# Cross-attention kernel: the prelude's weights and first tile split by halves, rows normalised in two groups, queries in three f32r products, and one low part moved later in the loop

## The chip, the cores and the metric

The kernel runs on one core of one Trainium2 chip. The metric is the device time of one execution in microseconds (us), as the median of several runs. Beside it there is one profiled execution with its trace.

## The reference

One perceiver layer in float32. The rows `x` are 16 batches of 64 rows of 512 features, and every batch has a context of 1601 rows of 512.

```python
x = x + xattn(_layernorm(x), ctx, ctx, mask, ...)   # 16 heads of 32
x = x + attn(_layernorm(x), ...)                    # self-attention with a rotation
x = x + ffn(_layernorm(x), ...)                     # ternary weights, quantised rows

query = split_heads(q @ w_q.T + b_q)
key   = split_heads(k @ w_k.T + b_k)
value = split_heads(v @ w_v.T + b_v)
attn  = softmax(query key^T / sqrt(32), masked);  x = attn value;  return x @ w_o.T + b_o
```

The change touches the first of the three lines only: the normalised rows, their queries, and the keys and values of the contexts.

## The kernel before

The program has three stages. The **prelude** loads the weights and the first context, makes half of batch 0's keys and part of its values, normalises the 1024 rows and makes all queries. The **loop** goes over 16 batches in two phases each (`s` = 0 and 1, of 8 heads). In each phase TensorE alternates between attention work and the "fills" of keys and values that are needed a little later, in phase 1 those of the next batch. The **tail** holds the output projection, self-attention and the feed-forward part. There is no planner: every engine's program is written out by hand, and semaphores order the engines.

**Three products.** A float32 value is held as a high part (the f32r copy that ScalarE writes) and a low part (value minus high part, by VectorE). `split_products` (L331) takes four chunks `k` of 128 features and issues three f32r matmuls for each (L335, L336, L337): high by high, high by low, low by high. One fill is 12 matmuls. A context is cut into four tiles of 512, 256, 512 and 322 columns, taken in the order 2, 0, 1, 3. `split` (L479) makes a tile's two parts in two halves; it is line L488 on ScalarE and L491 on VectorE, and the low part is written over the raw tile.

**Fills.** `pe_fill` (L340) waits for both halves of a tile at the first fill that reads it (L343 to L346) and for its PSUM bank to be emptied. The prelude has the 15 fills of phase 1: 0 and 1 are keys of tile 2; 2 and 3 of tile 0; 4 and 6 of tile 1; 8 and 10 of tile 3; 5, 7, 9 and 11 to 14 are values (512 columns each). `empty_fill` (L457) takes them out of PSUM: ScalarE takes fills 0 to 5, 7, 9, 12 and 14, VectorE 6, 8, 10, 11 and 13. Banks bind at fills 8, 10 and 11, which use the same one: 10 starts only after VectorE has emptied 8, and 11 only after it has emptied 10.

**Prelude, queue by queue.** SyncE issues the loads in this order (L1245 to L1258): key weights `w_raw0`, tile 2, three small biases, tiles 0 and 1, value weights `w_raw1`, tile 3, the rows `x_n`, then (once the key weights are split) the query weights into `w_raw0`, and the mask. ScalarE and VectorE split each as it comes (L1294 to L1302, L1353 to L1360). TensorE begins with a wait for `consts_ready` (L1411), which GpSimd sets after it has built the identity (L1270), and for the whole key weights. VectorE empties fill 6, then runs `prepare_rows` (L1332): statistics of all 8 row tiles, a square root on ScalarE (`layernorm_sqrt`, L686), 8 normalisations (L1336); only then it empties fill 8. After the last fill `turn_rows` (L1391) transposes each row tile into one of three PSUM banks, and ScalarE and VectorE in turn copy it to `x_nT` (`empty_pre`, L637). `queries` (L1399) makes 8 banks of queries with 4 plain float32 matmuls each (L1407).

**Loop, phase 1.** TensorE's order (`pe_phase`, L362) is four score blocks with fills 0 to 3, fills 4 and 5, then `turn(0)`, fill 6, `turn(1)`, fill 7, `turn(2)`, fill 8, `turn(3)`, fill 9, and so on. `turn(i)` (L393) transposes the probabilities of head group `i` into four PSUM banks (L406); from `turn(1)` on it waits until ScalarE and VectorE have both laid the turn before out of these banks (`lay`, L494; lines L454 and L455). ScalarE's order there is: exponential 2 (L511), `lay(0)`, exponential 3, `lay(1)` (L523 to L530). VectorE's order is L614 to L621: normalise 0, normalise 1, low part of tile 3 (`split`), `lay(0)`, empty 6, normalise 2 (L577, L579), `lay(1)`, normalise 3, `lay(2)`. Fill 8 is the first that reads tile 3.

Of the kernel before, what the change touches and what calls it, by code (L numbers as in the profile page):

```python
# [33 lines left out]
P = 128  # L34
B, S, D = 16, 64, 512
# [5 lines left out]
KC = D // P  # L41
ROWS = B * S
# [80 lines left out]
def build(nc, x, ctx, mask, xw_q, xb_q, xw_k, xb_k, xw_v, xb_v, xw_o, xb_o,  # L123
          aw_q, ab_q, aw_k, ab_k, aw_v, ab_v, aw_o, ab_o, rot_c, rot_s,
          w_gate, w_up, w_down, out):
    with ExitStack() as whole:
# [203 lines left out]

        def split_products(pe, psum, pairs):  # L331
# [8 lines left out]
        def pe_fill(pe, b, s, n, first=False):  # L340

            kind, j, i = FILLS[s][n]
            if s == 1 and (kind, i) == ("k", 0):  # L343
# [6 lines left out]
            if kind == "k":  # L350
                g = HG * (1 - s) + i
                gs = slice(g * P, (g + 1) * P)
                mm = split_products(pe, PS[:, bank, 0:TILE_COLS[j]], [
                    (wk_hi[:, k, gs], wk_lo[:, k, gs], c_hi[j][:, k, :], c_lo[j][:, k, :]) for k in range(KC)])
# [200 lines left out]
        def dve_phase(dve, b, s, fills, tiles, more):  # L555
# [36 lines left out]
            if s == 0:  # L592
# [44 lines left out]
        def empty_pre(name, eng, f):  # L637
# [606 lines left out]
        def _(sp):  # L1244
            sp.dma_start(w_raw[0][:, :, :], xw_k).then_inc(w_loaded[0], 16)  # L1245
            load_tile(sp, 0, 2)
            for dst, src in ((bk_col, xb_k), (bv_col, xb_v), (bq_col, xb_q)):
# [5 lines left out]
            sp.dma_start(x_n[:, :, :], x.rearrange("(t p) d -> p t d", p=P)).then_inc(x_loaded, 16)  # L1253
            sp.wait_ge(w_lo_ready, 1)
            sp.wait_ge(w_hi_ready, 1)
            sp.dma_start(w_raw[0][:, :, :], xw_q).then_inc(w_loaded[0], 16)
# [25 lines left out]
        def _(act):  # L1282
            def w_high(i, dst):
                act.wait_ge(w_loaded[i], 16)
                act.activation(dst[:, :, :], w_raw[i][:, :, :], ACT.Copy).then_inc(w_hi_ready, 1)
# [14 lines left out]
            split("act", act, -1, 1, first=True)  # L1300
            w_high(1, wv_hi)
# [17 lines left out]
        def _(dve):  # L1319
            def w_low(i, dst, hi):  # L1320
                dve.wait_ge(w_hi_ready, i + 1)
                dve.tensor_tensor(dst[:, :, :], w_raw[i][:, :, :], hi[:, :, :].bitcast(F32),
                                  ALU.subtract).then_inc(w_lo_ready, 1)
# [35 lines left out]
            w_low(1, wv_lo, wv_hi)  # L1359
# [20 lines left out]
        def _(pe):  # L1380
# [103 lines left out]
```

## Time and profile before

| what | value |
|---|---|
| median of 3 runs | 1963.99 us (1962.19 to 1964.77) |
| the profiled execution's own time | 1964.29 us |
| its span, first to last instruction | 1962.5 us |
| TensorE busy | 1879.1 us, 96% of the span |
| VectorE busy | 1026.2 us, 52% |
| ScalarE busy | 745.9 us, 38% |
| prelude, to the first score matmul of the loop | 94.26 us |
| loop, one batch of two phases | about 97.6 us |

An engine is "idle before" an instruction when nothing of it ran; the profile names what ended that idle time. PE is TensorE, DVE VectorE, ACT ScalarE, POOL GpSimd, SPq the queue of SyncE that issues transfers. Matmuls overlap, so the distance between two starts, not the duration, is what one costs. In the chain of waits a matmul's time is such a distance.

### The profile page before, as it was taken

The page shows a single profiled execution, that of the slowest core. Times are in us where ns is not written, and L with a number is a line of the kernel's source. Part 1 is how long each engine was busy: PE and PEld are TensorE (multiplying, and loading weights), DVE is VectorE, ACT ScalarE, POOL GpSimd, SP SyncE. Part 2 cuts the span into 40 slices and gives each one's busy share as a digit, 9 for nine tenths or more (in the row PEclk, how much of TensorE's full clock was granted, in tenths as well). Part 3 has the DMA queues.
Part 4 walks back from the last instruction along what each step waited for, and adds up shares of the span by engine and source line. Part 5 has one row for each costly group of instructions (what it writes and reads, how often), then busy time and mean ns, then how long its engine had stood idle before and what let it go on. Part 6 is the DMA issues. An engine that isn't in the chain of part 4 may idle for free.

```text
span 1962.5 us, 46096 instructions
## 1 busy us (share of the span) xinstructions
PE 1879.1 (96%) x20610; PEld 1367.4 (70%) x20610; DVE 1026.2 (52%) x2432; ACT 745.9 (38%) x1123; POOL 24.7 (1%) x34
## 2 busy tenths in 40 slices
PE   6999999999999999999999999999999988999898
PEld 5577777777777777777777777777777764458343
DVE  4254545454545454545454545454645445545876
ACT  3143434343434343434343434343434322455333
POOL 0000000000000000000000000000000003100000
PEclk9999999999999999999999999999999998995999
DMA  5020202020202020202020202020202023550000
GB/s 191 1 69 2 68 2 68 2 69 1 69 1 69 2 68 2 69 1 69 2 68 2 69 2 69 2 68 2 69 2 68 2 91 144 97 175 11 1 17 28
DMA packets 57973, 88.54 MB, mean 45 GB/s; under 512 B 18992, under 2 KB 35376, under 8 KB 56368
## 3 DMA queue, kind: packets, MB, share of 16 engines
q1 hardware_dynamic: 57776, 85.59, 13.9%
q8 instruction: 163, 2.67, 0.6%
q14 instruction: 34, 0.28, 0.0%
HBM read 81.39 MB, written 4.19 MB: 44 GB/s over the span
## 4 chain that ended last, share of the span: by engine, by line
PE 87%; DVE 7%; ACT 4%; issue 2%; ACTq 0%; POOL 0%; DVEq 0%; POOLq 0%
PE PS L335 21%; PE PS L336 18%; PE PS L337 18%; PE PS L768 6%; PE PS L389 5%; PE PS L406 5%; PE PS L425 5%; ACT prob L511 3%; PE PS L798 2%; PE PS L900 1%; PE PS L1407 1%; DVE c_lo L491 1%; DVE probT L455 1%; DVE prob L579 1%; PE PS L842 1%
## 5 line engine op out<-in xcount | busy, mean ns | idle before, releaser
L335 PE MATMUL PS<-c_hi,wk_hi 128*128 128x512 f32 (+2 forms) x1024 | 375.2, 366 | 16.9 <-POOL ident L1270 12.5
L336 PE MATMUL PS<-c_lo,wk_hi 128*128 128x512 f32 (+2 forms) x1024 | 355.2, 347 | 0.0
L337 PE MATMUL PS<-c_hi,wk_lo 128*128 128x512 f32 (+2 forms) x1024 | 352.0, 344 | 0.0
L335 PE MATMUL PS<-wv_hi,c_hi 128*128 128x512 f32 (+1 forms) x832 | 340.7, 409 | 0.6 <-DVE kT L471 0.6
L336 PE MATMUL PS<-wv_lo,c_hi 128*128 128x512 f32 (+1 forms) x832 | 330.8, 398 | 0.0
L337 PE MATMUL PS<-wv_hi,c_lo 128*128 128x512 f32 (+1 forms) x832 | 326.8, 393 | 0.0
L469 ACT ACTIVATE kT<-PS,bk_col 128x512 f32<-128x512 f32 (+2 forms) x176 | 111.5, 633 | 522.4 <-PE PS L337 522.4
L571 DVE CUSTOM_DVE_ANT_0 prob<-PS,nmask,nmax 128x402 f32<-128x402 f32 x384 | 221.2, 633 | 154.2 <-issue 154.2
L335 PEld LDWEIGHTS PS<-c_hi,wk_hi 128*128 128x128 f32 x1024 | 192.9, 188 | 120.9 <-issue 48.4
L511 ACT ACTIVATE prob<-prob,nmax 128x1608 f32<-128x1608 f32 x128 | 208.4, 1632 | 16.1 <-DVE nmax L571 16.1
L337 PEld LDWEIGHTS PS<-c_hi,wk_lo 128*128 128x128 f32 x1024 | 193.3, 189 | 22.8
L336 PEld LDWEIGHTS PS<-c_lo,wk_hi 128*128 128x128 f32 x1024 | 193.6, 189 | 17.8
L454 ACT ACTIVATE v_sb<-PS 128x512 f32<-128x512 f32 (+1 forms) x128 | 73.0, 596 | 327.9 <-PE PS L337 213.7
L335 PEld LDWEIGHTS PS<-wv_hi,c_hi 128*128 128x128 f32 (+1 forms) x832 | 153.3, 184 | 44.3 <-DVE kT L471 1.0
L337 PEld LDWEIGHTS PS<-wv_hi,c_lo 128*128 128x128 f32 (+1 forms) x832 | 153.3, 184 | 40.8
L336 PEld LDWEIGHTS PS<-wv_lo,c_hi 128*128 128x128 f32 (+1 forms) x832 | 153.4, 184 | 33.5
L406 PEld LDWEIGHTS PS<-ident,prob 64*128 64x128 f32 x3328 | 116.6, 142 | 67.1 <-issue 50.8
L491 DVE TENSOR_TENSOR c_lo<-c_raw,c_hi 128x1024 fp32r<-128x1024 f32 (+2 forms) x128 | 121.0, 987 | 76.5 <-ACT c_hi L488 76.5
L454 ACT ACTIVATE probT<-PS 128x512 f32<-128x512 f32 (+1 forms) x256 | 118.1, 513 | 104.8 <-PE PS L406 103.4
L406 PE MATMUL PS<-ident,prob 64*128 64x64 f32 x3328 | 133.8, 229 | 25.0 <-DVE probT L455 19.3
L455 DVE COPY probT<-PS 128x512 f32<-128x512 f32 (+1 forms) x256 | 139.0, 585 | 32.6 <-PE PS L406 30.8
L455 DVE COPY v_sb<-PS 128x512 f32<-128x512 f32 x80 | 55.2, 691 | 189.9 <-PE PS L337 189.9
(157 smaller groups left out, 1754.5 us busy)
## 6 DMA issues: line engine op xcount, KB each, us to landing
c_raw<-in_ctx SPq DMA_DIRECT2D x32, 1024.0 KB, 5.3
c_raw<-in_ctx SPq DMA_DIRECT2D x16, 644.0 KB, 4.6
c_raw<-in_ctx SPq DMA_DIRECT2D x16, 512.0 KB, 4.4
raw<-in_w_gate SPq DMA_DIRECT2D x1, 4096.0 KB, 14.4
raw<-in_w_up SPq DMA_DIRECT2D x1, 4096.0 KB, 22.8
raw<-in_w_down SPq DMA_DIRECT2D x1, 4096.0 KB, 13.8
x_n<-in_x SPq DMA_DIRECT2D x1, 2048.0 KB, 17.1
x_res<-in_x SPq DMA_DIRECT2D x1, 2048.0 KB, 8.5
```

Source lines behind the costliest of these rows:

```text
L335: pe.matmul(psum, lh, rh, start=(i == 0), stop=False)
L336: pe.matmul(psum, lh, rl, start=False, stop=False)
L337: last = pe.matmul(psum, ll, rh, start=False, stop=(i == n - 1))
L389: mm = pe.matmul(PS[S * h:S * h + S, i, 0:SW], q_now[rows, s, h, :], kT[rows, HG * s + h, n * SW:(n + 1) * SW], start=True, stop=True)
L406: mm = pe.transpose(PS[:, 2 * part + h, at:at + S], prob[i][rows, c * P:(c + 1) * P], ident[rows, rows])
L454: return eng.activation(dst, src, ACT.Copy)
L455: return eng.tensor_copy(dst, src)
L469: ins = eng.activation(dst, src, ACT.Identity, bias=bk_col[:, g:g + 1])
L491: eng.tensor_tensor(c_lo[j][:, ks, :], c_raw[j][:, ks, :], hi.bitcast(F32), ALU.subtract).then_inc(lo_ready, 1)
L511: act.activation(prob[i][:, 0:S2W], prob[i][:, 0:S2W], ACT.Exp, scale=-1.0, bias=nmax[:, i, SB - 1:SB], accum_out=rsum[:, i:i + 1]).then_i ...
L571: dve.tensor_tensor_reduce(prob[i][:, keys_of], PS[:, i, 0:SW], nmask[:, keys_of], 1.0, nmax[:, i, n - 1:n] if n else BIG, ALU.add, ALU.mi ...
L768: mm = pe.matmul(psum, lhs(k), rhs(k), start=(k == 0), stop=(k == KC - 1))
```

## The change

The first two loads are cut into halves of two chunks each (`w_first`, `c_first` are new semaphores), and TensorE starts its first fill when the first halves have been split; `consts_ready` is waited for before `turn_rows` instead. Rows are normalised in two groups of four tiles, with VectorE's empties 8, 10 and 11 between the steps. The rows get a high part (ScalarE, from PSUM) and a low part (VectorE, from PSUM), kept as `[P, RT, KC, P]`; the query weights are split as well (the high part over `w_raw1`, the low part in place), and a query bank is 12 f32r matmuls instead of 4 float32 ones. In the loop's phase 1 VectorE makes tile 3's low part after `lay(1)` and runs normalise 2 before empty 6.

```diff
+        x_lo = Area(x_n_at).put("x_lo", [P, RT, KC, P], F32R)
+        wq_lo, wq_hi = (Area(at).put(n, [P, KC, D], F32R) for n, at in zip(("wq_lo", "wq_hi"), w_raw_at))
-        x_nT = rest.put("x_nT", [P, KC, ROWS])
+        x_hi = rest.put("x_hi", [P, RT, KC, P], F32R)
...
-        pre_ring = Ring([0, 1, 2], ["act" if n % 2 == 0 else "dve" for n in range(len(PRE_FILLS))])
+        pre_ring = Ring([0, 1, 2], ["dve" if f[0] == "x" or f[2] else "act" for f in PRE_FILLS])
...
 def split_products(pe, psum, pairs, ready=None):
...
+                if ready:
+                    ready(i)
...
             else:
+                lay("dve", dve, b, s, 0)
+                normalise(2)
+                empty(6)
+                lay("dve", dve, b, s, 1)
                 if tiles:
                     split("dve", dve, b, 3)
-                lay("dve", dve, b, s, 0)
-                empty(6)
-                normalise(2)
-                lay("dve", dve, b, s, 1)
                 normalise(3)
...
-                ins = copy(name, eng, x_nT[:, :, t * P:(t + 1) * P], src.rearrange("p (k c) -> p k c", k=KC))
+                eng.wait_ge(x_hi_ready, t + 1)
+                ins = eng.tensor_tensor(x_lo[:, t, :, :], src.rearrange("p (k c) -> p k c", k=KC),
+                                        x_hi[:, t, :, :].bitcast(F32), ALU.subtract)
...
         def _(sp):
-            sp.dma_start(w_raw[0][:, :, :], xw_k).then_inc(w_loaded[0], 16)
-            load_tile(sp, 0, 2)
+            sp.dma_start(w_raw[0][:, 0:2, :], xw_k[:, 0:2, :]).then_inc(w_first, 16)
+            sp.dma_start(c_raw[2][:, 0:2, :], ctx[0, :, 0:2, cols]).then_inc(c_first, 16)
+            sp.dma_start(w_raw[0][:, 2:4, :], xw_k[:, 2:4, :]).then_inc(w_loaded[0], 16)
+            sp.dma_start(c_raw[2][:, 2:4, :], ctx[0, :, 2:4, cols]).then_inc(c_loaded[2], 16)
...
         def _(act):
-            w_high(0, wk_hi)
-            split("act", act, -1, 2, first=True)
+            for ks, w_there, c_there in ((slice(0, 2), w_first, c_first), (slice(2, 4), w_loaded[0], c_loaded[2])):
+                act.wait_ge(w_there, 16)
+                act.activation(wk_hi[:, ks, :], w_raw[0][:, ks, :], ACT.Copy).then_inc(w_hi_ready, 1)
+                act.wait_ge(c_there, 16)
+                act.activation(c_hi[2][:, ks, :], c_raw[2][:, ks, :], ACT.Copy).then_inc(hi_ready, 1)
...
             for n in range(2, 6):
                 empty(n)
-            layernorm_sqrt(act, range(RT), rt_, ln_step, ln_sqrt)
-            for n in range(6, NF[1]):
+            act.wait_ge(w_lo_ready, 3)
+            w_high(0, 32, wq_hi)
+            empty(7)
+            layernorm_sqrt(act, GROUPS[0], rt_, ln_step, ln_sqrt)
+            empty(9)
+            layernorm_sqrt(act, GROUPS[1], rt_, ln_step, ln_sqrt)
+            for n in range(10, NF[1]):
                 empty(n)
-            xq(*PRE_FILLS)
+            for t in range(RT):
+                n = pre_at[("x", t, 0)]
+                act.wait_ge(pre_filled, n + 1)
+                act.activation(x_hi[:, t, :, :], PS[:, pre_ring.bank(n), :].rearrange("p (k c) -> p k c", k=KC),
+                               ACT.Copy).then_inc(x_hi_ready, 1)
+            xq(*PRE_FILLS[RT:])
...
         def _(dve):
             empty(6)
-            prepare_rows()
-            for n in range(7, NF[1]):
-                empty(n)
+            row_stats(GROUPS[0])
+            empty(8)
+            normalise_rows(GROUPS[0])
+            empty(10)
+            row_stats(GROUPS[1])
+            empty(11)
+            normalise_rows(GROUPS[1])
+            w_low(0, 4, wq_lo, wq_hi)
+            empty(13)
             prepare_mask()
...
         def _(pe):
-                    for k in range(KC):
-                        mm = pe.matmul(PS[:, bank, :], w_raw[0][:, k, g * P:(g + 1) * P],
-                                       x_nT[:, k, h * BANK:(h + 1) * BANK], start=(k == 0), stop=(k == KC - 1))
+                    if g == 0:
+                        m = pre_at[("x", GROUPS[h][-1], 0)]
+                        pe.wait_ge(pre_emptied[pre_ring.engines[m]], pre_ring.emptied(m))
+                    mm = split_products(pe, PS[:, bank, :].rearrange("p (t c) -> p t c", c=P), [
+                        (wq_hi[:, k, gs], wq_lo[:, k, gs], x_hi[:, ts, k, :], x_lo[:, ts, k, :]) for k in range(KC)])
...
-            pe.wait_ge(consts_ready, 1)
-            pe.wait_ge(w_hi_ready, 1)
-            pe.wait_ge(w_lo_ready, 1)
-            fills(0, 4)
+            pe_fill(pe, -1, 1, 0, first=True, part_ready=half_there)
+            fills(1, 4)
...
+            pe.wait_ge(consts_ready, 1)
             turn_rows()
```

`half_there(k)` waits, at k = 0 and k = 2, until 1 (then 2) of the halves of `wk_hi`, `wk_lo`, `c_hi2` and `c_lo2` are done.

## Rows read from the trace of the kernel before

**Rows 1.** The page: span, and the engines' busy time.

```profile
span 1962.5 us, 46096 instructions
PE 1879.1 (96%) x20610; PEld 1367.4 (70%) x20610; DVE 1026.2 (52%) x2432; ACT 745.9 (38%) x1123; POOL 24.7 (1%) x34
```

**Rows 2.** Who TensorE waited for: us in total, times, longest us.

```profile
PE PS L406 <- DVE probT L455: 19.3, 17, 1.5
PE PS L335 <- POOL ident L1270: 12.5, 1, 12.5
...
PE PS L335 <- DVE kT L471: 5.1, 2, 4.4
```

**Rows 3.** Timeline of the opening: start us, us, engine line op out<-in, idle before.

```profile
5.55 1.91 ACT L1285 ACTIVATE wk_hi<-w_raw 128x2048 fp32r<-128x2048 f32 x1 [3.55 <-DMA w_raw<-in_xw_k]
...
8.48 2.00 ACT L488 ACTIVATE c_hi<-c_raw 128x1024 fp32r<-128x1024 f32 x2 [1.02 <-DMA c_raw<-in_ctx]
9.70 2.35 DVE L491 TENSOR_TENSOR c_lo<-c_raw,c_hi 128x1024 fp32r<-128x1024 f32 x2
...
12.31 2.01 ACT L488 ACTIVATE c_hi<-c_raw 128x1024 fp32r<-128x1024 f32 x2 [1.82 <-DMA c_raw<-in_ctx]
...
13.40 2.36 DVE L491 TENSOR_TENSOR c_lo<-c_raw,c_hi 128x1024 fp32r<-128x1024 f32 x2 [1.26 <-ACT c_hi L488]
```

**Rows 4.** DMA issues: transfer, engine, count, KB each, us to landing.

```profile
w_raw<-in_xw_q SPq DMA_DIRECT2D x1, 1024.0 KB, 17.9
```

**Rows 5.** Chain of waits, prelude: start us, us, what (a matmul's step).

```profile
13.69 0.43 PE PS L337
...
59.66 0.24 PE PS L337
...
64.64 27.72 PE PS L1407 x64
```

**Rows 6.** Timeline of the prelude's fills: TensorE, ScalarE, VectorE.

```profile
26.91 0.40 PE L335 MATMUL PS<-wv_hi,c_hi 128*128 128x512 f32 x1
...
30.52 1.28 ACT L690 ACT_TABLE_LOAD   x1
...
31.71 4.83 DVE L666 BATCH_NORM_STATS2 stat<-x_n 128x6 f32<-128x512 f32 x8
...
38.79 3.74 DVE L1336 TENSOR_SCALAR x_n<-x_n,mv,rt 128x512 f32<-128x512 f32 x8
...
43.05 0.41 PE L335 MATMUL PS<-c_hi,wk_hi 128*128 128x322 f32 x1 [4.43 <-DVE kT L471]
...
46.68 0.79 PE L335 MATMUL PS<-wv_hi,c_hi 128*128 128x512 f32 x1 [0.65 <-DVE kT L471]
```

**Rows 7.** Stretches: window, length, busy PE, PEld, DVE, ACT, POOL (count), clock, DMA.

```profile
46.70:50.70 4.00, 4.00 (x10) 3.14 (x11) 0.00 (x0) 0.00 (x0) 0.00 (x0) 0.51 0.00 0
57.76:61.02 3.26, 3.26 (x22) 2.35 (x20) 3.15 (x5) 1.08 (x2) 0.00 (x0) 1.00 0.00 0
```

**Rows 8.** Timeline of the row turn: TensorE, ScalarE, VectorE.

```profile
59.74 4.03 PE L1396 MATMUL PS<-ident,x_n 128*128 128x128 f32 x32
...
62.45 0.60 ACT L454 ACTIVATE x_nT<-PS 128x512 f32<-128x512 f32 x1 [0.61 <-PE PS L1396]
...
62.89 0.69 DVE L455 COPY x_nT<-PS 128x512 f32<-128x512 f32 x1 [0.44 <-PE PS L1396]
```

**Rows 9.** Timeline of phase 1 of batch 1 in the loop: three engines.

```profile
260.06 1.56 DVE L491 TENSOR_TENSOR c_lo<-c_raw,c_hi 128x644 fp32r<-128x644 f32 x2
...
260.73 0.91 ACT L454 ACTIVATE probT<-PS 128x512 f32<-128x512 f32 x2
...
261.54 1.08 DVE L455 COPY probT<-PS 128x512 f32<-128x512 f32 x2
...
262.76 1.03 PE L406 MATMUL PS<-ident,prob 64*128 64x64 f32 x26 [1.11 <-DVE probT L455]
...
267.67 0.42 PE L335 MATMUL PS<-c_hi,wk_hi 128*128 128x322 f32 x1
```

More of the change, by code:

```diff
@@ L254, in build @@
         w_loaded = [sem(f"w_loaded{i}") for i in range(2)]
+        w_first, c_first = sem("w_first"), sem("c_first")
+        x_hi_ready = sem("x_hi_ready")
         x_loaded = sem("x_loaded")
@@ L328, in per_batch, with split_products @@
             return b * n + value
-        def split_products(pe, psum, pairs):
+        def split_products(pe, psum, pairs, ready=None):
             n = len(pairs)
             for i, (lh, ll, rh, rl) in enumerate(pairs):
+                if ready:
+                    ready(i)
                 pe.matmul(psum, lh, rh, start=(i == 0), stop=False)
@@ L338, in split_products, with pe_fill @@
             return last
-        def pe_fill(pe, b, s, n, first=False):
+        def pe_fill(pe, b, s, n, first=False, part_ready=None):
             kind, j, i = FILLS[s][n]
-            if s == 1 and (kind, i) == ("k", 0):
+            if s == 1 and (kind, i) == ("k", 0) and not part_ready:
                 ready = 2 * TILE_ORDER.index(j) + 2
@@ L353, in pe_fill @@
                 mm = split_products(pe, PS[:, bank, 0:TILE_COLS[j]], [
-                    (wk_hi[:, k, gs], wk_lo[:, k, gs], c_hi[j][:, k, :], c_lo[j][:, k, :]) for k in range(KC)])
+                    (wk_hi[:, k, gs], wk_lo[:, k, gs], c_hi[j][:, k, :], c_lo[j][:, k, :]) for k in range(KC)], part_ready)
             else:
@@ L1253, in _ @@
             sp.dma_start(x_n[:, :, :], x.rearrange("(t p) d -> p t d", p=P)).then_inc(x_loaded, 16)
-            sp.wait_ge(w_lo_ready, 1)
-            sp.wait_ge(w_hi_ready, 1)
+            sp.wait_ge(w_lo_ready, 2)
+            sp.wait_ge(w_hi_ready, 2)
             sp.dma_start(w_raw[0][:, :, :], xw_q).then_inc(w_loaded[0], 16)
@@ L1282, in _, with w_high @@
         def _(act):
-            def w_high(i, dst):
-                act.wait_ge(w_loaded[i], 16)
+            def w_high(i, count, dst):
+                act.wait_ge(w_loaded[i], count)
                 act.activation(dst[:, :, :], w_raw[i][:, :, :], ACT.Copy).then_inc(w_hi_ready, 1)
@@ L1300, in _ @@
             split("act", act, -1, 1, first=True)
-            w_high(1, wv_hi)
+            w_high(1, 16, wv_hi)
             split("act", act, -1, 3, first=True)
@@ L1319, in _, with w_low @@
         def _(dve):
-            def w_low(i, dst, hi):
-                dve.wait_ge(w_hi_ready, i + 1)
+            def w_low(i, count, dst, hi):
+                dve.wait_ge(w_hi_ready, count)
                 dve.tensor_tensor(dst[:, :, :], w_raw[i][:, :, :], hi[:, :, :].bitcast(F32),
@@ L1330, in xq, with row_stats, normalise_rows @@
                     empty_pre("dve", dve, f)
-            def prepare_rows():
-                layernorm_stats(dve, range(RT), lambda t: dve.wait_ge(x_loaded, 16), x_n, stat, mv, rt_,
+            def row_stats(tiles):
+                layernorm_stats(dve, tiles, lambda t: dve.wait_ge(x_loaded, 16), x_n, stat, mv, rt_,
                                 ln_step, ln_sqrt)
-                for t in range(RT):
+            def normalise_rows(tiles):
+                for t in tiles:
                     dve.tensor_scalar(x_n[:, t, :], x_n[:, t, :], mv[:, t, 0:1], rt_[4][:, t:t + 1],
@@ L1351, in prepare_mask @@
                 dve.tensor_scalar(any_rep[:, :], any_rep[:, :], any_key[:, 0:1], None, ALU.mult).then_inc(capped, 1)
-            w_low(0, wk_lo, wk_hi)
-            split("dve", dve, -1, 2, first=True)
+            for half in range(2):
+                ks = slice(2 * half, 2 * half + 2)
+                dve.wait_ge(w_hi_ready, half + 1)
+                dve.tensor_tensor(wk_lo[:, ks, :], w_raw[0][:, ks, :], wk_hi[:, ks, :].bitcast(F32),
+                                  ALU.subtract).then_inc(w_lo_ready, 1)
+                dve.wait_ge(hi_ready, half + 1)
+                dve.tensor_tensor(c_lo[2][:, ks, :], c_raw[2][:, ks, :], c_hi[2][:, ks, :].bitcast(F32),
+                                  ALU.subtract).then_inc(lo_ready, 1)
             dve.wait_ge(small_loaded, 48)
@@ L1358, in _ @@
             split("dve", dve, -1, 1, first=True)
[L1359 removed]
+            w_low(1, 3, wv_lo, wv_hi)
             split("dve", dve, -1, 3, first=True)
             empty(6)
[L1362 to L1364 removed]
+            row_stats(GROUPS[0])
[7 more added lines that the diff above has]
+            empty(13)
             prepare_mask()
@@ L1402, in queries, with half_there @@
                     if (g, h) == (0, 0):
-                        pe.wait_ge(w_loaded[0], 32)
-                        for m in (RT - 2, RT - 1):
-                            pe.wait_ge(pre_emptied[pre_ring.engines[m]], pre_ring.emptied(m))
-                    for k in range(KC):
-                        mm = pe.matmul(PS[:, bank, :], w_raw[0][:, k, g * P:(g + 1) * P],
-                                       x_nT[:, k, h * BANK:(h + 1) * BANK], start=(k == 0), stop=(k == KC - 1))
-                    mm.then_inc(pre_filled, 1)
-            pe.wait_ge(consts_ready, 1)
-            pe.wait_ge(w_hi_ready, 1)
-            pe.wait_ge(w_lo_ready, 1)
-            fills(0, 4)
-            pe.wait_ge(w_hi_ready, 2)
-            pe.wait_ge(w_lo_ready, 2)
-            fills(5, NF[1] - 1)
+                        pe.wait_ge(w_hi_ready, 4)
+                        pe.wait_ge(w_lo_ready, 4)
+                    if g == 0:
+                        m = pre_at[("x", GROUPS[h][-1], 0)]
+                        pe.wait_ge(pre_emptied[pre_ring.engines[m]], pre_ring.emptied(m))
+                    gs, ts = slice(g * P, (g + 1) * P), slice(GROUPS[h][0], GROUPS[h][-1] + 1)
+                    mm = split_products(pe, PS[:, bank, :].rearrange("p (t c) -> p t c", c=P), [
+                        (wq_hi[:, k, gs], wq_lo[:, k, gs], x_hi[:, ts, k, :], x_lo[:, ts, k, :]) for k in range(KC)])
+                    mm.then_inc(pre_filled, 1)
+            def half_there(k):
+                if k % 2 == 0:
+                    for ready in (w_hi_ready, hi_ready, w_lo_ready, lo_ready):
+                        pe.wait_ge(ready, k // 2 + 1)
+            pe_fill(pe, -1, 1, 0, first=True, part_ready=half_there)
+            fills(1, 4)
+            pe.wait_ge(w_hi_ready, 3)
+            pe.wait_ge(w_lo_ready, 3)
+            fills(5, NF[1] - 1)
+            pe.wait_ge(consts_ready, 1)
             turn_rows()
```

3 lines of the change are left out of this document (added).

## Prediction

> **What bounds the kernel now.** I begin with the page's engine line: TensorE is busy for 1879.1 of 1962.5 us [rows 1], so the time is TensorE's work plus its holes, and another engine matters only where it makes a hole. The view of waits then lists the holes [rows 2]. Three concern this change: 12.5 us before the first matmul, 5.1 us in the prelude ended by VectorE's `kT`, and 19.3 us in 17 waits of the turns (L406) for VectorE's `lay`. I read these places in the timeline. The profiled execution took 1964.29 us, 1.8 us more than its span; the median of the runs is 0.3 us lower. I count against the profiled execution.
>
> **Opening.** The key weights land at 5.55 and tile 2 at 8.48, each ending an idle stretch of ScalarE [rows 3]: 2.93 us for 1024 KB. A half should thus land about 1.47 us before its whole, the transfers following each other in order: weights 4.1 and 7.0, tile 5.5 and 8.5. A half's high part takes 1.00 us (2.00 for two) and a low part 1.18 (2.35 for two) [rows 3]. Estimated: weights high 5.1, low 6.3; tile high 6.5, low 7.7. TensorE starts at about 7.8 rather than 12.5. `consts_ready`, now waited for after the fills, is hidden by some 40 us of them.
>
> The first matmuls are 0.43 us apart, the later ones 0.24 [rows 5]: half speed at first. Six of them last to 10.4, the second halves are split by 10.7 (8.5 + 1.0 + 1.2), and fill 0 ends near 13, fill 1 near 15.6. There the gain is capped: fill 2 needs tile 0, whose transfer ends an idle stretch of ScalarE at 12.31 and whose low part is ready at 13.40 + 2.36 = 15.76 [rows 3]. The change doesn't move that; the queue carries the same bytes before it. From 15.9 on, fills 2 and 3 take 2.8 each (12 steps of 0.232, the 0.24 before rounding) and fill 4, half as wide, 1.4, so fill 5 starts at 22.9 against 26.91 [rows 6]: **4.0 us gained**. Two more issues on SyncE hide behind a queue that is already full of bytes.
>
> Here the Trainium skill speaks against halves. "DMA: Bandwidth & Descriptors", section "Rules for kernel authors", wants 1 MiB or more per transfer, and its "Anatomy of one DMA" gives a fixed 2 us for each transfer on GpSimd's path. Were that paid in series, two more transfers would delay tile 0 by an estimated 4 us and cancel this gain. The trace shows neither such a gap between two whole transfers nor a halved load.
>
> **The stall in the fills.** Before, VectorE runs 8 statistics (4.83 us), the small steps and 8 normalisations (3.74 us) without a break, so fill 10 waits 4.43 us for fill 8's bank [rows 6]. After that TensorE runs at 1.2 GHz: granted clock 0.51, with 10 matmuls in 4.00 us [rows 7]. From 26.91 to the first row transpose at 59.74 [rows 6, 8] are 32.8 us. The ten fills 5 to 14 need, at full speed, 7 value fills of 2.79, one of 1.40 and two of 1.79 (12 steps of 0.149 for 322 columns): 24.5, plus the 0.65 us wait of fill 11 [rows 6], which stays as VectorE can empty fill 10 only after it. So 7.6 us can go: 4.43 of hole and 3.2 of slow clock.
>
> Is the cover real? In the new order fill 6 ends at 27.1 and VectorE empties it by 27.6; 4 statistics take 2.4, to 30.0. Between statistics and normalisation lay 2.25 us of small steps (36.54 to 38.79 [rows 6]); I put 0.6 ahead of the root, to 30.6, and 1.1 behind it. The square root waits longer: ScalarE first makes the query weights' high part (1.91 us, as for the key weights [rows 3]), which land at about 27.7 (17.9 us after their issue [rows 4]), then empties fill 7, ready at 29.9, loads its table (1.28 [rows 6]) and takes the root at 32.0. VectorE's small steps then last to 33.1, and fill 8's bank is free at 33.7. Fill 10 wants it at 34.4, so 0.7 us is to spare. The second group's work falls beside fills 11 to 14, which need no bank from VectorE. **7.6 us gained**, and the fills end near 48.1.
>
> **Row turn.** Before: 59.74 to 64.64, 4.9 us, two engines sharing 8 copies [rows 5, 8]. Now each tile passes ScalarE (0.60) and then VectorE (0.69, a copy from PSUM [rows 8]; the subtraction from PSUM is taken as the same). VectorE still has the second normalisation to do, to 43.7, the query weights' low part (2.3, as for a tile as large [rows 3]), fill 13 (0.7) and the mask (3.3 us long before [rows 7]), and is free at about 50.0. From there it needs 0.67 per tile; the first query bank is the sixth tile's, so queries start at about 54.1: 6.0 us after the fills. **1.1 us lost.**
>
> **Queries.** 32 float32 matmuls take 27.72 us [rows 5], 0.866 each. The new ones are 96 of 0.232: 22.3. **5.4 us gained.** No row shows an f32r moving operand in four pieces; bounds are 0.232 (contiguous f32r) and 0.866 (float32). I take the low one, as each piece is still 128 contiguous columns.
>
> **Loop.** VectorE puts 1.56 us of tile 3's low part before `lay(0)`, and `turn(1)` starts at 262.76, 0.14 after that `lay` ends (261.54 + 1.08) [rows 9]. Without it VectorE's `lay(0)` runs from 260.06 to 261.14. What is late next is ScalarE's `lay(0)`, 260.73 + 0.91 = 261.64 [rows 9]; it follows exponential 2 and doesn't move. With the same 0.14, `turn(1)` starts at 261.78: 0.98 us gained of the 1.11. The 19.3 us of [rows 2] hold 15 of these, one in phase 1 of each batch but the last, and two elsewhere that stay. **15 × 0.98 = 14.7 us.** The low part then runs after `lay(1)`, from about 263.7 to 265.2, and fill 8, its first reader, starts at 266.7 (267.67 less the gain): 1.5 us to spare. Normalise 3, queued behind it, ends at 266.4, and `turn(3)` wants it at 268.6.
>
> **Sum.** 4.0 + 7.6 − 1.1 + 5.4 = 15.9 in the prelude, 14.7 in the loop: 30.6. 1964.29 − 30.6 = 1933.7 for the profiled execution, **1933.4** for the median.
>
> **Rivals.**
> - *Slower.* The segmented f32r operand runs at the float32 pace. 96 × 0.866 = 83.1 instead of 22.3: 60.8 us later, 1994. The other parts give 25.2 us, so the sign turns where one matmul costs (27.7 + 25.2) / 96 = 0.55 us. Nothing in the trace excludes it. Chance 0.03.
> - *The clock falls in the row turn.* The transposes now leave holes, and queries begin at 1.2 GHz; at the stall that cost 3.2 us, so 1937. Against it: after 4.03 us of nothing but transposes [rows 8] the queries ran at their steady 0.433 us per record (27.72 / 64 [rows 5]). Chance 0.12. The Trainium skill, "TensorE: Matmul & The Clock Gate", section "Part 4: PE-mode transpose", says that transposes don't count as activity for the clock; by that rule this case would be likelier.
> - *The opening gains nothing.* The halves land together, or push tile 0 back: 4.0 us less, 1937. Chance 0.10.
> - *The stall moves.* If the query weights land more than 0.7 us later than assumed, fill 10 waits again; a wait of 1 to 4 us with a slow clock behind it gives 1935 to 1941. Chance 0.10.
> - *The change doesn't do what it says in the loop.* `turn(1)` stays where it is, or fill 8 waits as long for the low part: 14.7 us less, 1948. The 1.5 us in hand speak against it. Chance 0.07.
> - The forecast has the remaining 0.58.
>
> **Numbers.** A measurement of this kernel can tell 0.2%, about 4 us, from no change. All cases but the first are faster by more: 0.96 faster, 0.01 same, 0.03 slower. The range leaves out the first and the loop rival. Its upper end takes the stall's worst, 1941, and 1 us for small shifts; its lower end adds the 0.13 × 15 = 2.0 us if ScalarE doesn't bind, and 3 us if the row turn costs nothing more and fill 2 starts early: 1928 to 1942.
>
> **What would show it.** Right: the first matmul near 7.8 and fill 5 near 22.9; no wait of TensorE over 1 us between 16 and 48, and no granted clock below 1.00 there; 96 query matmuls at 0.232; 15 waits of L406 gone, with `turn(1)` right behind ScalarE's L454; the loop's first score matmul near 78.4 instead of 94.3. Wrong: a wait of L335 for `c_lo` at fill 8 or for `kT` at fill 10, query steps above 0.25, a granted clock of about 0.5 after the turn, or a first matmul later than 9.

## The result and the profile after

The changed kernel takes 1931.42 us in the median of 4 runs (1930.15 to 1932.42), the kernel before 1964.38 us (1962.19 to 1969.91): a ratio of 0.9829, with a 95% interval of 0.9810 to 0.9847. The forecast was 1933.4 within 1928 to 1942. The profiled execution took 1932.42 us, its span is 1930.6 us: 31.9 us shorter than the span before [rows 1], where the sum said 30.6.

The page after, and TensorE's waits over the whole span (us in total, times, longest us). Line numbers are those of the changed kernel: L343 to L345 are the three products, L414 the turns, L1436 the row transposes, L433 the weighing of the values, L397 the scores.

```profile
span 1930.6 us, 46185 instructions
PE 1869.6 (97%) x20631; PEld 1373.6 (71%) x20642; DVE 1031.2 (53%) x2444; ACT 748.8 (39%) x1130; POOL 24.7 (1%) x34
```

```profile
PE PS L343 <- DVE c_lo L1387: 9.0, 2, 8.2
...
PE PS L414 <- DVE probT L463: 1.7, 2, 1.0
...
PE PS L1436 <- DVE x_lo L654: 1.2, 2, 1.0
...
PE PS L343 <- DVE kT L479: 0.6, 1, 0.6
```

Against [rows 2]: the 19.3 us in 17 waits of the turns are 1.7 in 2, the 12.5 us of the opening are 9.0, and of the 5.1 us for `kT` only the 0.6 of fill 11 is left. TensorE's busy time fell by 9.5 us (1879.1 to 1869.6), about what the faster queries (5.9) and the slow clock behind the stall (3.2) make together; the other 22.4 us are holes that went.

The same places of both timelines show where the 31.9 us come from. A row gives the start of the event in the trace, in us from the span's start.

| event | before | forecast | after | gained since the row above: forecast, measured |
|---|---|---|---|---|
| first matmul | 12.47 | 7.8 | 8.19 | |
| fill 5 starts | 26.91 | 22.9 | 23.11 | 4.0, 3.80 |
| first row transpose | 59.74 | 48.1 | 48.55 | 7.6, 7.39 |
| first query matmul | 64.64 | 54.1 | 54.31 | -1.1, -0.86 |
| first score matmul of the loop | 94.26 | 78.4 | 77.84 | 5.4, 6.09 |
| last batch's phase 1 starts | 1606.43 | | 1575.31 | 14.7, 14.70 |
| end of the span | 1962.5 | | 1930.6 | 0, 0.78 |

The opening in the timeline after, ScalarE, VectorE and TensorE:

```profile
4.08 1.06 ACT L1309 ACTIVATE wk_hi<-w_raw 128x1024 fp32r<-128x1024 f32 x1 [2.08 <-DMA w_raw<-in_xw_k]
...
5.73 1.06 ACT L1311 ACTIVATE c_hi<-c_raw 128x1024 fp32r<-128x1024 f32 x1 [0.59 <-DMA c_raw<-in_ctx]
...
6.82 1.23 DVE L1387 TENSOR_TENSOR c_lo<-c_raw,c_hi 128x1024 fp32r<-128x1024 f32 x1 [0.43 <-ACT c_hi L1311]
...
8.19 0.77 PE L343 MATMUL PS<-c_hi,wk_hi 128*128 128x512 f32 x1 [8.19 <-DVE c_lo L1387]
...
9.44 1.06 ACT L1311 ACTIVATE c_hi<-c_raw 128x1024 fp32r<-128x1024 f32 x1 [0.28 <-DMA c_raw<-in_ctx]
...
11.90 0.47 PE L343 MATMUL PS<-c_hi,wk_hi 128*128 128x512 f32 x1 [0.80 <-DVE c_lo L1387]
...
12.49 2.01 ACT L496 ACTIVATE c_hi<-c_raw 128x1024 fp32r<-128x1024 f32 x2 [2.00 <-DMA c_raw<-in_ctx]
...
13.58 2.36 DVE L499 TENSOR_TENSOR c_lo<-c_raw,c_hi 128x1024 fp32r<-128x1024 f32 x2 [1.75 <-ACT c_hi L496]
...
15.92 0.40 PE L345 MATMUL PS<-c_hi,wk_lo 128*128 128x512 f32 x1
16.16 0.40 PE L343 MATMUL PS<-c_hi,wk_hi 128*128 128x512 f32 x1
```

The first halves land one behind the other, at 4.08 and 5.73 (forecast 4.1 and 5.5), and 8.19 is the end of the chain that the sum laid out. The last half lands at 9.44, 0.96 later than the whole tile did [rows 3], so fill 0 has a hole of 0.80 us. Tile 0 lands only 0.18 later, at 12.49, and its low part is done at 15.94 (13.58 + 2.36). The last two lines are the end of fill 1 and the start of fill 2: 0.24 apart, an ordinary step.

The fills and the row turn after (timeline), then busy times by stretch (window, its length, TensorE, its weight loads, VectorE, ScalarE and GpSimd, granted clock, DMA):

```profile
30.91 1.28 ACT L700 ACT_TABLE_LOAD   x1
...
33.48 0.55 DVE L479 TENSOR_SCALAR kT<-PS,bk_col 128x322 f32<-128x322 f32 x1
33.95 1.91 DVE L1364 TENSOR_SCALAR x_n<-x_n,mv,rt 128x512 f32<-128x512 f32 x4
...
37.26 0.50 PE L343 MATMUL PS<-wv_hi,c_hi 128*128 128x512 f32 x1 [0.64 <-DVE kT L479]
...
50.23 1.89 DVE L654 TENSOR_TENSOR x_lo<-PS,x_hi 128x512 fp32r<-128x512 f32 x3
...
50.98 1.85 PE L1436 MATMUL PS<-ident,x_n 128*128 128x128 f32 x12 [0.95 <-DVE x_lo L654]
...
53.12 1.26 PE L1436 MATMUL PS<-ident,x_n 128*128 128x128 f32 x8 [0.29 <-DVE x_lo L654]
...
55.11 0.39 PE L343 MATMUL PS<-x_hi,wq_hi 128*128 128x512 f32 x1
...
55.79 0.39 PE L343 MATMUL PS<-x_hi,wq_hi 128*128 128x512 f32 x1
```

```profile
23.11:48.55 25.44, 24.80 (x122) 20.09 (x121) 18.58 (x45) 6.49 (x9) 0.00 (x0) 1.00 0.23 65
48.55:54.31 5.76, 4.52 (x33) 3.33 (x31) 5.24 (x9) 4.34 (x8) 0.00 (x0) 1.00 0.01 1
54.31:77.84 23.53, 22.41 (x99) 18.27 (x99) 4.59 (x7) 3.67 (x7) 0.37 (x4) 1.00 0.00 1
```

Fill 8 is out of its bank at 34.0 (forecast 33.7), in time for fill 10, and no stretch has the 0.51 of [rows 7]. In the row turn TensorE waits twice for VectorE's low part, as expected, and the granted clock stays at 1.00. The last two lines are three query matmuls apart: 0.68 us, 0.227 each.

Phase 1 of batch 1 in the loop after, VectorE, ScalarE, TensorE; it answers to [rows 9]:

```profile
242.43 1.08 DVE L463 COPY probT<-PS 128x512 f32<-128x512 f32 x2
...
243.11 0.91 ACT L462 ACTIVATE probT<-PS 128x512 f32<-128x512 f32 x2
...
244.12 1.03 PE L414 MATMUL PS<-ident,prob 64*128 64x64 f32 x26
...
245.99 1.56 DVE L499 TENSOR_TENSOR c_lo<-c_raw,c_hi 128x644 fp32r<-128x644 f32 x2
...
249.01 0.42 PE L343 MATMUL PS<-c_hi,wk_hi 128*128 128x322 f32 x1
```

VectorE's `lay(0)` is done at 243.51; `turn(1)` starts at 244.12, 0.10 after ScalarE's `lay(0)` ends (243.11 + 0.91). The low part ends at 247.55, 1.46 us before fill 8 reads it.

### The profile page after: what moved, and what is told of

Its sections match the earlier page's. It is cut to its first block, busy times and chain, and to the rows that moved or that the text cites. A ratio compares the mean times of both kernels' runs of the same rounds, so it can differ in the third digit from the quotient of the medians.

```text
span 1930.6 us, 46185 instructions
## 1 busy us (share of the span) xinstructions
PE 1869.6 (97%) x20631; PEld 1373.6 (71%) x20642; DVE 1031.2 (53%) x2444; ACT 748.8 (39%) x1130; POOL 24.7 (1%) x34
## 4 chain that ended last, share of the span: by engine, by line
PE 92%; DVE 4%; ACT 1%; issue 1%; DMA 0%; SPq 0%; ACTq 0%; DVEq 0%
PE PS L343 23%; PE PS L344 20%; PE PS L345 20%; PE PS L414 6%; PE PS L778 6%; PE PS L397 6%; PE PS L433 5%; PE PS L808 2%; PE PS L910 1%; PE PS L852 1%; PE PS L837 1%; PE PS L825 1%; ACT prob L519 0%; DMA c_raw<-in_ctx 0%; DVE raw L1044 0%
## 5 line engine op out<-in xcount | busy, mean ns | idle before, releaser
L343 PE MATMUL PS<-c_hi,wk_hi 128*128 128x512 f32 (+2 forms) x1024 | 374.5, 366 | 9.0 <-DVE c_lo L1387 9.0
L345 PE MATMUL PS<-c_hi,wk_lo 128*128 128x512 f32 (+2 forms) x1024 | 351.4, 343 | 0.0
L343 PE MATMUL PS<-wv_hi,c_hi 128*128 128x512 f32 (+1 forms) x832 | 339.8, 408 | 0.6 <-DVE kT L479 0.6
L345 PE MATMUL PS<-wv_hi,c_lo 128*128 128x512 f32 (+1 forms) x832 | 326.2, 392 | 0.0
L343 PEld LDWEIGHTS PS<-c_hi,wk_hi 128*128 128x128 f32 x1024 | 192.3, 188 | 113.2 <-issue 58.2
L345 PEld LDWEIGHTS PS<-c_hi,wk_lo 128*128 128x128 f32 x1024 | 192.8, 188 | 23.2 <-issue 0.4
L343 PEld LDWEIGHTS PS<-wv_hi,c_hi 128*128 128x128 f32 (+1 forms) x832 | 152.7, 184 | 44.0 <-DVE kT L479 0.9
L345 PEld LDWEIGHTS PS<-wv_hi,c_lo 128*128 128x128 f32 (+1 forms) x832 | 152.9, 184 | 40.6
L414 PEld LDWEIGHTS PS<-ident,prob 64*128 64x128 f32 x3328 | 116.6, 142 | 50.9 <-issue 40.1
L414 PE MATMUL PS<-ident,prob 64*128 64x64 f32 x3328 | 133.8, 229 | 8.8 <-DVE prob L587 3.9
## 6 DMA issues: line engine op xcount, KB each, us to landing
raw<-in_w_up SPq DMA_DIRECT2D x1, 4096.0 KB, 23.1
```

What stands on the lines that cost most here:

```text
L414: mm = pe.transpose(PS[:, 2 * part + h, at:at + S], prob[i][rows, c * P:(c + 1) * P], ident[rows, rows])
```

## The experiments

Each kernel differs from the one before or from the changed one by one edit. Ratios are to the kernel before, measured on the same chip. Beside the ratio, an experiment is read from its trace: the start of the loop, the distance from `turn(0)` to `turn(1)` in phase 1 (3.75 before, 2.73 after, the same in all 15 batches within 0.01) and the length of phase 1 (50.64 before, 49.62 after).

**The loop's part alone.**

```diff
 (before, dve_phase, s == 1)
-                if tiles:
-                    split("dve", dve, b, 3)
                 lay("dve", dve, b, s, 0)
-                empty(6)
                 normalise(2)
+                empty(6)
                 lay("dve", dve, b, s, 1)
+                if tiles:
+                    split("dve", dve, b, 3)
                 normalise(3)
```

> The kernel before with the loop's part alone (VectorE's low part of tile 3 after lay(1), normalise 2 ahead of empty 6). Theory (the loop's gain is TensorE's wait for VectorE's lay(0), and it stands by itself): turn(0) to turn(1) in phase 1 falls from 3.75 to 2.73 us in 15 batches, 15 x 1.02 = 15.3 us less in the loop, the prelude unchanged with the loop's first score matmul at 94.3; about 1949 us. Rival (part of the gain was lent by the earlier loop start): under 10 us less, with the turns still 3 us or more apart.

Measured: 1950.51 us, ratio 0.9918 (0.9900 to 0.9935). The turns are 2.73 us apart in all 15 batches, and the 15 phases take 744.29 us together instead of 759.55: 15.26 less. TensorE's waits for VectorE's `lay`, over the whole span:

```profile
PE PS L406 <- DVE probT L455: 2.4, 2, 1.4
```

Phase 1 is shorter by just what the first turn gained, 1.02 us. So the second move of the edit, normalise 2 ahead of empty 6, both behind `lay(0)`, shows no gain of its own; no run separates the two moves. The loop began at 95.6, 1.3 us later than expected: fill 5 started 0.7 late, as the clock rose later in the opening (first full step at 18.05, 16.48 before), and 0.6 came in at the stall, where the granted clock was already 0.50 in the hole. The profiled execution was the slowest of the four (1955.57): after the start of the last batch's phase 1, behind all the turns that the edit shortens, it took 4.0 us more than the profile before.

**The prelude's parts alone** (the changed kernel with the loop order of before).

```diff
 (after, dve_phase, s == 1)
+                if tiles:
+                    split("dve", dve, b, 3)
                 lay("dve", dve, b, s, 0)
-                normalise(2)
                 empty(6)
+                normalise(2)
                 lay("dve", dve, b, s, 1)
-                if tiles:
-                    split("dve", dve, b, 3)
                 normalise(3)
```

> The changed kernel with the loop's order of before. Theory (the two halves of the gain are independent): loop starts at 77.8 as in the changed kernel, turn(0) to turn(1) is 3.75 again, 16 waits of L414 for VectorE come back; about 1947 us. Rival (a loop that starts earlier also runs earlier into its transfers): the loop from its first score matmul to the last batch's second phase differs from the 1512 us of before by more than 3 us.

Measured: 1947.44 us, ratio 0.9899 (0.9884 to 0.9913). The loop starts at 78.84 and lasts 1512.18 us, as before the change (1512.17); the turns are 3.75 apart again. The start is 1.0 us later than expected, as the opening was slow for longer (fill 5 at 24.07). TensorE's waits in its loop:

```profile
PE PS L414 <- DVE probT L463: 17.7, 16, 1.1
```

So the two halves of the gain stand apart.

**The opening alone.**

```diff
 (before)
-            sp.dma_start(w_raw[0][:, :, :], xw_k).then_inc(w_loaded[0], 16)
-            load_tile(sp, 0, 2)
+            sp.dma_start(w_raw[0][:, 0:2, :], xw_k[:, 0:2, :]).then_inc(w_first, 16)
+            sp.dma_start(c_raw[2][:, 0:2, :], ctx[0, :, 0:2, cols]).then_inc(c_first, 16)
+            sp.dma_start(w_raw[0][:, 2:4, :], xw_k[:, 2:4, :]).then_inc(w_loaded[0], 16)
+            sp.dma_start(c_raw[2][:, 2:4, :], ctx[0, :, 2:4, cols]).then_inc(c_loaded[2], 16)
...
-            pe.wait_ge(consts_ready, 1)
...
-            fills(0, 4)
+            pe_fill(pe, -1, 1, 0, first=True, part_ready=half_there)
+            fills(1, 4)
...
+            pe.wait_ge(consts_ready, 1)
             turn_rows()
```

> The kernel before with the halved first loads and the later wait for the identity alone. Theory (the stall at fill 10 hangs on fill 6 through VectorE's queue, so it moves along): first matmul at 8.2, fill 5 at 23.1 instead of 26.9, the 4.4 us wait for fill 8's bank unchanged, loop start at 90.5; 3.8 us less, about 1960.5. Rival (the statistics hang on the landing of the rows): the wait at fill 10 grows to about 8 us and nothing is gained.

Measured: 1961.64 us, ratio 0.9969 (0.9957 to 0.9981). First matmul at 8.62, fill 5 at 23.80, loop start at 91.57: 2.69 us gained, not 3.8. In its timeline the stall has moved along with its size unchanged, but fill 10 behind it is slow. Below the timeline, two stretches with their granted clock (third number from the end): the end of the hole in this kernel, and the first matmuls behind the hole in the kernel before:

```profile
39.94 0.64 PE L338 MATMUL PS<-c_hi,wk_hi 128*128 128x322 f32 x1 [4.42 <-DVE kT L474]
...
44.17 0.80 PE L338 MATMUL PS<-wv_hi,c_hi 128*128 128x512 f32 x1 [0.65 <-DVE kT L474]
```

```profile
37.60:39.90 2.30, 0.00 (x0) 0.00 (x0) 2.28 (x5) 0.00 (x0) 0.00 (x0) 0.50 0.00 0
```

```profile
43.05:43.80 0.75, 0.75 (x5) 0.75 (x6) 0.00 (x0) 0.00 (x0) 0.00 (x0) 1.00 0.00 0
```

From fill 10 to fill 11 it is 4.23 us; in [rows 6] it was 3.63 (43.05 to 46.68). Here the clock had fallen inside the hole, before only behind it. Of these 0.6 us 0.2 came back behind fill 11: from fill 5 to the first transpose it is 33.25 us for 32.83. The other 0.7 of the missing 1.1 us lie in the opening: fill 5 at 23.80 and not 23.1, with full step only from 13.84. The theory holds for the stall, and the rival falls.

**Two groups of rows alone.**

```diff
 (before)
-            prepare_rows()
-            for n in range(7, NF[1]):
-                empty(n)
+            row_stats(GROUPS[0])
+            empty(8)
+            normalise_rows(GROUPS[0])
+            empty(10)
+            row_stats(GROUPS[1])
+            empty(11)
+            normalise_rows(GROUPS[1])
+            empty(13)
```

ScalarE's two roots stand after its empties 7 and 9 there, as in the changed kernel.

> The kernel before with rows normalised in two groups and VectorE's empties between them, alone. Theory: the 4.4 us wait and the 3.2 us of half clock go together, 7.6 us less, loop start near 86.7, granted clock 1.00 from 16.7 on; about 1957. Rival (the square root behind ScalarE's fill 7 is late): a wait of 1 us or more for fill 8's bank stays, and with it some matmuls 0.43 us apart.

Measured: 1958.09 us, ratio 0.9955 (0.9938 to 0.9972); loop start 87.17. Fill 5 came 0.73 us later than before, at 27.64, and the ten fills from there took 25.43 us instead of 32.83: 7.40 less. They run without a stall and at full clock:

```profile
27.64:53.07 25.43, 24.78 (x123) 20.08 (x121) 16.57 (x44) 4.57 (x8) 0.00 (x0) 1.00 0.01 2
```

**The queries alone.** The edits of the diff at `x_lo`, `x_hi`, `wq_hi`, `wq_lo` and `queries`, with the query weights split at the places that they have in the changed kernel.

```diff
 (before, queries)
-                    for k in range(KC):
-                        mm = pe.matmul(PS[:, bank, :], w_raw[0][:, k, g * P:(g + 1) * P],
-                                       x_nT[:, k, h * BANK:(h + 1) * BANK], start=(k == 0), stop=(k == KC - 1))
+                    mm = split_products(pe, PS[:, bank, :].rearrange("p (t c) -> p t c", c=P), [
+                        (wq_hi[:, k, gs], wq_lo[:, k, gs], x_hi[:, ts, k, :], x_lo[:, ts, k, :]) for k in range(KC)])
```

> The kernel before with the split rows, split query weights and three f32r products for the queries alone. Theory: 96 matmuls 0.227 us apart take 21.8 us instead of 27.7, and the row turn, each tile passing two engines, takes about 0.8 to 1.2 us longer; 5 us less, loop start near 89.3, about 1959.5. Rival (the splitting of the query weights sits on the path): the wait for fill 8's bank grows by the 1.9 us of ScalarE's high part and the gain falls to 3 us or less.

Measured: 1960.22 us, ratio 0.9976 (0.9963 to 0.9990). Loop start 89.07, 5.19 us earlier; the row turn takes 5.89 us (4.90 before), from the first query matmul to the loop it is 23.54 (29.62 before), and the stall at fill 10 keeps its size:

```profile
PE PS L340 <- DVE kT L476: 5.1, 2, 4.4
```

The three parts of the prelude give 2.69 + 7.09 + 5.19 = 14.97 us by their loop starts, and 16.42 together. Of the missing 1.45, 1.37 lie before fill 5, which started 3.11 earlier, 0.73 later and 0.05 earlier in the three, and 3.80 earlier in the changed kernel. From fill 5 to the loop the three add up to 12.54, against 12.62. So the parts do add up, and what is missing is the opening, which varies from profile to profile.

**Only the wait for the identity moved.**

```diff
 (before)
-            pe.wait_ge(consts_ready, 1)
             pe.wait_ge(w_hi_ready, 1)
...
             fills(5, NF[1] - 1)
+            pe.wait_ge(consts_ready, 1)
             turn_rows()
```

> The kernel before with nothing but the wait for the identity moved behind the fills. Theory (the loads and the splits set the start, the identity only ends last): first matmul at 12.1 instead of 12.47, ended by VectorE's low part of tile 2; 0.4 us less, not to be told from none. Rival (the identity itself was the cause of the 12.5 us hole): the first matmul comes before 11.

Measured: 1966.16 us in one run, fill 5 at 27.09. The first matmul is now ended by the low part, at nearly the same time:

```profile
12.42 0.76 PE L335 MATMUL PS<-c_hi,wk_hi 128*128 128x512 f32 x1 [12.42 <-DVE c_lo L491]
```

The releaser that [rows 2] names for the 12.5 us hole was the last of two that ended together. Taking it away alone gives nothing; the gain comes from the halves.

**The mask prepared later.**

```diff
 (after)
-            prepare_mask()
-            xq(*PRE_FILLS)
+            xq(*PRE_FILLS[:RT])
+            prepare_mask()
+            xq(*PRE_FILLS[RT:])
```

> The changed kernel with VectorE's preparation of the mask put between the rows' low parts and the queries' empties. Theory (the mask's 3.3 us end 0.4 us after the first row tile is ready for VectorE): the first low part of the rows starts at about 49.9 instead of 50.23, queries start 0.3 us earlier. Rival (the chain TensorE, ScalarE, VectorE over three banks is the bound): the first low part starts earlier but queries start as before.

Measured in one run (1934.61 us): the first low part starts 1.38 us after the first row transpose instead of 1.68, but the queries start 5.66 after it instead of 5.76. The expectation of 0.3 us is missed: most of it is lost again, so the row turn is mainly the chain over three banks, not the mask.

**The rows' high part contiguous.**

```diff
 (after)
-        x_hi = rest.put("x_hi", [P, RT, KC, P], F32R)
+        x_hi = rest.put("x_hi", [P, KC, RT, P], F32R)
...
-                        (wq_hi[:, k, gs], wq_lo[:, k, gs], x_hi[:, ts, k, :], x_lo[:, ts, k, :]) for k in range(KC)])
+                        (wq_hi[:, k, gs], wq_lo[:, k, gs], x_hi[:, k, ts, :], x_lo[:, ts, k, :]) for k in range(KC)])
```

> The changed kernel with the rows' high part kept so that the 512 columns of a query matmul are contiguous; the low part still lies in four pieces. Theory (pieces of 128 columns cost nothing): all three products stay 0.227 us apart, like those of the changed kernel. Rival (the pieces are what makes the queries' matmuls 0.227 and not the 0.232 of the fills): two of three products take 0.232, query banks 2.77 us instead of 2.72.

Measured in one run (1934.17 us): 23.55 us from the first query matmul to the loop, against 23.53. Pieces of 128 columns in the high part, which two of the three products read, cost nothing; the low part stayed in pieces. This run also shows the opening's other face; in the changed kernel's profile the step was 0.30 and then 0.23 from 11.90 on, here it falls to that only near 17:

```profile
8.20 0.76 PE L343 MATMUL PS<-c_hi,wk_hi 128*128 128x512 f32 x1 [8.20 <-DVE c_lo L1387]
...
12.09 0.77 PE L343 MATMUL PS<-c_hi,wk_hi 128*128 128x512 f32 x1 [0.99 <-DVE c_lo L1387]
...
16.49 0.63 PE L344 MATMUL PS<-c_lo,wk_hi 128*128 128x512 f32 x1
16.91 0.43 PE L345 MATMUL PS<-c_hi,wk_lo 128*128 128x512 f32 x1
17.18 0.40 PE L343 MATMUL PS<-c_hi,wk_hi 128*128 128x512 f32 x1
17.41 0.40 PE L344 MATMUL PS<-c_lo,wk_hi 128*128 128x512 f32 x1
```

Fill 5 starts at 25.55 here, 2.4 us later than in the changed kernel's profile. The kernel with the late mask had it at 25.70.

**Three variants of the changed kernel, beside the changed kernel itself.** First, fill 4 emptied later:

```diff
 (after, act_phase)
             raise_exp(1)
-            empty(4)
+            if s == 0:
+                empty(4)
             raise_exp(2)
             if s == 1:
                 lay("act", act, b, s, 0)
+                empty(4)
             raise_exp(3)
```

> The changed kernel with ScalarE emptying fill 4 after lay(0) instead of between exponentials 1 and 2, in the loop's phase 1. Theory (what ends last before turn(1) is now ScalarE's lay(0), 0.16 us after TensorE is free): turn(0) to turn(1) falls from 2.73 to 2.57, phase 1 from 49.62 to 49.46, 15 x 0.16 = 2.4 us less than the changed kernel. Rival (TensorE itself is the bound there): phase 1 stays at 49.62.

Measured: 1929.58 us (1927.4 to 1932.84), ratio 0.9816 (0.9801 to 0.9831). The turns are 2.57 apart, and the 15 phases take 741.74 us, 2.54 less than the changed kernel's 744.28. ScalarE's `lay(0)` and `turn(1)`, now no longer tied:

```profile
242.93 0.90 ACT L462 ACTIVATE probT<-PS 128x512 f32<-128x512 f32 x2
...
244.13 1.03 PE L414 MATMUL PS<-ident,prob 64*128 64x64 f32 x26
```

That `lay` ends at 243.83, 0.3 us ahead of the turn: ScalarE was what ended last in the changed kernel, as the prediction's loop part says.

Second, matmuls on ones until the data are there:

```diff
 (after)
+            pe.wait_ge(ones_ready, 1)
+            for _ in range(17):
+                pe.matmul(PS[:, 0, 0:P], any_rep[:, :], any_rep[:, :], start=True, stop=True)
             pe_fill(pe, -1, 1, 0, first=True, part_ready=half_there)
```

GpSimd fills the tile of ones first there.

> The changed kernel with 17 float32 matmuls of 128 columns on a tile of ones ahead of the first fill; their result is not used. Theory (where the clock rises in the opening depends on TensorE's work before it; from 8.2 on it is slow for 3.3 to 8.7 us and the hole between the two halves can keep it slow): all real matmuls of fill 0 are 0.23 us apart, fill 2 waits for tile 0's low part, fill 5 starts at 23.1 whatever the run; 0 to 2.6 us less than the changed kernel. Rival (the hole of 1 us resets it all the same): the matmuls after the hole are 0.43 us apart and fill 5 starts at 24 or later.

Measured: 1932.36 us (1930.8 to 1935.67), ratio 0.9830 (0.9815 to 0.9845). The opening does what the theory says: fill 0 runs at full step from its first matmul, over a longer hole too, and fill 5 starts at 23.30.

```profile
0.98 6.13 PE L1460 MATMUL PS<-any_rep 128*128 128x128 f32 x34 [0.98 <-POOL any_rep L1281]
8.42 0.47 PE L343 MATMUL PS<-c_hi,wk_hi 128*128 128x512 f32 x1 [1.31 <-DVE c_lo L1387]
8.72 0.39 PE L344 MATMUL PS<-c_lo,wk_hi 128*128 128x512 f32 x1
...
11.68 0.47 PE L343 MATMUL PS<-c_hi,wk_hi 128*128 128x512 f32 x1 [1.64 <-DVE c_lo L1387]
11.99 0.39 PE L344 MATMUL PS<-c_lo,wk_hi 128*128 128x512 f32 x1
```

The time shows no gain. In the changed kernel's profile of the same job fill 5 began at 23.20 anyway, and the runs spread over more than the 0 to 2.6 us at stake: on time, this one is inconclusive.

Third, all together: fill 4 later, the matmuls on ones and the mask later, each with its edit from above.

> The changed kernel with the three small changes together: fill 4 emptied after lay(0), 17 matmuls on ones ahead of the first fill, the mask prepared after the rows' low parts. Theory (they touch different holes): 2.4 + 0 to 2.6 + 0.1, so 2.5 to 5 us less than the changed kernel, about 1928. Rival (each is within the spread of the runs): the interval holds no difference to the changed kernel.

Measured: 1929.31 us (1928.82 to 1930.66), ratio 0.9813 (0.9800 to 0.9827); turns 2.57 apart, fill 5 at 22.91. And the changed kernel again, with no edit:

> The changed kernel once more, beside the three variants on the same chip. Theory (its opening varies with the moment at which the clock rises): fill 5 anywhere from 23.1 to 25.7, the span 1930 to 1933, turn(0) to turn(1) 2.73 in all 15 batches. Rival (the first profile was an exception): turns of other lengths, or a wait of TensorE between 16 and 48 us.

Measured: 1932.61 us (1931.24 to 1934.0), ratio 0.9829 (0.9816 to 0.9843); turns 2.73 apart, fill 5 at 23.20. All four runs with everything lie below all four of the changed kernel, by 3.3 us in the median, of which 2.5 to 2.7 is fill 4's by the lengths of phase 1 in the traces. The intervals of the two ratios overlap, though, and fill 4's edit alone reaches 1929.58.

## Why the prediction was right

The time came out where it was forecast, each part worked by the mechanism given, and no rival took place. Two things are luck: how close the opening came, and how close the loop did. Of the 1.3 us by which the span fell further than the sum, 0.78 come after the start of the last batch's phase 1, where nothing was forecast, and 0.7 in the queries.

- **Opening: right, with luck.** 3.80 us for 4.0. The start came 0.4 us late (8.19 for 7.8): the tile's first half landed 0.2 late, and its high and low part took 1.06 and 1.23 us rather than 1.00 and 1.18. The later halves were up to 1 us late, so fill 0 went on at 11.90 and not at 10.7. That this cost almost nothing is luck: the clock had risen by then, and its last six matmuls took 1.45 us where the step had about 2.3. Tile 0 hardly moved, but the cap did not bind in this profile, as fill 1 ended when the tile was ready (15.94); in the kernel with the matmuls on ones, whose fills come sooner, fill 2 does wait for it. The Trainium skill's fixed cost per transfer on GpSimd's path ("DMA: Bandwidth & Descriptors", "Anatomy of one DMA"), paid in series, would have moved tile 0 by an estimated 4 us; the trace shows 0.18, so here it is not paid in series. What the step did not foresee is that the clock's rise varies. In the seven profiles with halved loads and no matmuls on ones fill 5 started between 23.11 and 25.70, and the profile of the result is the earliest; between the middle ones with halved and with whole loads (23.80 and 27.09) the gain is 3.3 us.
- **Stall: right.** 7.39 us for 7.6, with the 0.65 us wait of fill 11 left as said. Two groups alone gave 7.40.
- **Row turn: right.** 0.86 us lost for 1.1. The tiles do wait for two engines; the mask, which the step blamed for the late start, is worth only 0.1 us (in the run with the late mask).
- **Queries: right in kind, too small.** 6.09 us for 5.4. A bank takes 2.72 us, so one matmul 0.227, not 0.232: 96 of them save 0.5 us more. The slow rival had 0.866 in its sum, with 0.55 as the turning point; the contiguous layout shows that the high part's pieces change nothing.
- **Loop: right.** Phase 1 lost 15.3 us, for 14.7: the lag behind ScalarE's `lay` is 0.10, not the 0.14 taken from VectorE's, so a turn gains 1.02 and not 0.98. That the loop as a whole lost 14.70 is partly luck, since the 16 phases 0 took 0.57 us longer in this execution (753.19 for 752.62).
- **The clock in the row turn: did not fall.** TensorE had 4.52 us of work in 5.76 there, nearly all transposes, at a granted clock of 1.00, and the queries ran at full step. By the Trainium skill's rule on transposes ("TensorE: Matmul & The Clock Gate", "Part 4: PE-mode transpose") a fall was likelier; over these 5.76 us the trace shows none, nor over the 5.89 us with the queries alone; a longer stretch is not shown.

## What to carry to other kernels

When a wait is shorter than the work put in front of its releaser, move that work behind the release, if its own reader comes late enough: 1.56 us of VectorE's work was free after `lay(1)` and cost 1.02 us a batch before `lay(0)`. Then look at once at what ends last next; here ScalarE was 0.16 us behind, and moving one copy gave 2.5 us more. A named releaser is only the last one: ask what would have ended the wait 0.05 us earlier.

## What was not expected of the hardware

- **The opening's clock.** TensorE's first matmuls came at 8.2 in two profiles; full step came by 11.90 in one (inside the hole) and near 17 in the other. TensorE had done nothing before in both. With work since 0.98 it was at full step from 8.42, through a hole of 1.64 us. What sets the moment without that work stays open.
- **The granted clock can read 1.00 while matmuls are 0.43 us apart.** In the kernel with the contiguous high part, this stretch has 9 matmuls of 512 columns in 4.00 us, so the step is the surer sign. This was seen only at the start of a program; behind the stall the clock read 0.51 with 10 matmuls in 4.00 us [rows 7]:

```profile
12.00:16.00 4.00, 3.92 (x9) 3.17 (x10) 1.99 (x3) 2.69 (x3) 0.54 (x4) 1.00 1.04 403
```

- **The same three products are 0.232 us apart in the fills and 0.227 in the queries.** The layout of the moving high part is not the reason (the contiguous layout); what is stays open.
- **Phase 0 varies.** It took between 46.67 and 47.87 us in both kernels (up to 49.28 in the loop's part alone), batch by batch and without a wait that the profile attributes to an engine. It was not followed up.
